# The halo row's value product on GpSimd and a ones matmul, in a fused attention and feed-forward kernel on eight cores

## The edit

The fourth value tile of chunk 1 goes. The halo row's gelu values, one for each key, are copied to `hg` (128 x 32). GpSimd multiplies each key block of `V_sb` by them, a scalar for each partition, and adds up the 32 products in `hsum`, in columns of `gT` that chunks of three tiles leave free. The 32 steps (`halo_sum`) are strewn between the residual adds: eight behind the last one of chunks 1, 2 and 3, two behind each other one from chunk 2 on. In chunk 4 (`HV`) VectorE splits `hsum` into two bf16 parts, and four matmuls with a 128 x 128 matrix of ones add them up over the partitions into a `ps_o` buffer, with every row the halo row; statistics, scaling and residual add of that tile are as before, in chunk 5. The halo's square sum is now made with the same ones matrix. The core of the diff:

```diff
-NT = [n + (c == HALO) for c, n in enumerate(TILES)]
+HV = 4
+N1 = [n + (c == HALO) for c, n in enumerate(TILES)]
+NT = [n + (c == HV) for c, n in enumerate(TILES)]
...
-        ones = sb(ctx, "ones", [128, 2], BF16)
+        ones = sb(ctx, "ones", [128, 128], BF16)
+        hg = sb(ctx, "hg", [128, NSB], F32)
+        hhi, hlo = [tmp[i].bitcast(BF16) for i in range(2)]
+            hsum, hprod = [gT.bitcast(F32).rearrange("p (s k) -> p s k", k=256)[:, :, o:o + 32]
+                           for o in (224, 192)]
...  # pool_program
-            for n in range(BASE[-1]):
-                residual(n)
+            def halo_sum(s):
+                V_s = V_sb[:, s * D:(s + 1) * D].rearrange("p (s k) -> p s k", k=32)
+                if s == 0:
+                    pool.wait_ge(s_hg, 1)
+                if s >= 2:
+                    pool.wait_ge(s_hsum, s - 1)
+                pool.tensor_scalar(out=hsum if s == 0 else hprod, in0=V_s,
+                                   scalar1=hg[:, s:s + 1], scalar2=None, op0=ALU.mult
+                                   ).then_inc(s_hprod, 1)
+                pool.wait_ge(s_hprod, s + 1)
+                if s > 0:
+                    pool.tensor_tensor(out=hsum, in0=hsum, in1=hprod, op=ALU.add
+                                       ).then_inc(s_hsum, 1)
+            todo = iter(range(NSB))
+            for c in range(NCH - 1):
+                for t in range(NT[c]):
+                    residual(BASE[c] + t)
+                    last = t == NT[c] - 1
+                    if HALO <= c < HV + (not last) and (last or c > HALO):
+                        for s in itertools.islice(todo, 8 if last else 2):
+                            halo_sum(s)
...  # pe_program
+            def halo_values(bank):
+                pe.wait_ge(s_hhl, 1)
+                for h in range(2):
+                    pe.matmul(bank[:, h * 512:(h + 1) * 512], ones,
+                              hhi[:, h * 512:(h + 1) * 512], start=True, stop=False)
+                    i = pe.matmul(bank[:, h * 512:(h + 1) * 512], ones,
+                                  hlo[:, h * 512:(h + 1) * 512], start=False, stop=True)
+                i.then_inc(p_o, 1)
...
+                    if w == TILES[c]:
+                        halo_values(ps_o[n % 2])
+                        continue
...  # dve_program
+            def halo_g():
+                dve.wait_ge(s_gel, NSB * (HALO + 1))
+                col = gT.rearrange("p (s k) -> p s k", k=512)[:, :, COLS[HALO] - 1:COLS[HALO]]
+                dve.tensor_copy(out=hg.rearrange("p (s k) -> p s k", k=1), in_=col
+                                ).then_inc(s_hg, 1)
+            def halo_hi_lo():
+                dve.wait_ge(p_l2, HV + 1)
+                dve.wait_ge(s_hsum, NSB - 1)
+                dve_hi = hhi.rearrange("p (s k) -> p s k", k=32)
+                dve_lo = hlo.rearrange("p (s k) -> p s k", k=32)
+                stepped(dve.tensor_copy(out=dve_hi, in_=hsum))
+                dve.tensor_tensor(out=dve_lo, in0=hsum, in1=dve_hi, op=ALU.subtract
+                                  ).then_inc(s_hhl, 1)
...
                     if w == 0:
                         l2_rows(c)
+                        if c == HALO:
+                            halo_g()
+                        if c == HV:
+                            halo_hi_lo()
```

More of the change, by code:

```diff
@@ L5 @@
 from contextlib import ExitStack
+import itertools
 F32 = mybir.dt.float32
@@ L23 @@
 HALO = 1
+HV = 4
 NCH = len(TILES)
 FIRST = [sum(TILES[:c]) for c in range(NCH)]
-NT = [n + (c == HALO) for c, n in enumerate(TILES)]
+N1 = [n + (c == HALO) for c, n in enumerate(TILES)]
+B1 = [sum(N1[:c]) for c in range(NCH)]
+NT = [n + (c == HV) for c, n in enumerate(TILES)]
 BASE = [sum(NT[:c]) for c in range(NCH)]
@@ L36, in ln1_during @@
         return []
-    of = {0: [0, 1], 1: [2, 3] if NT[c] == 3 else [2], 2: [] if NT[c] == 3 else [3]}
-    return [i for i in of.get(w, []) if i < NT[c + 1]]
+    of = {0: [0, 1], 1: [2, 3] if TILES[c] == 3 else [2], 2: [] if TILES[c] == 3 else [3]}
+    return [i for i in of.get(w, []) if i < N1[c + 1]]
 LPAD = 16
@@ L70, in ln1T_upto @@
     def ln1T_upto(n, slot):
-        return sum(1 for k in range(NT[0], n + 1) if k % 2 == slot)
+        return sum(1 for k in range(N1[0], n + 1) if k % 2 == slot)
     def ln2_upto(n, slot):
@@ L104, in build_program @@
         s_y, s_yst = sem("gated"), sem("out_scale")
+        s_hprod = sem("halo_product")
+        s_hg, s_hsum, s_hhl, s_hl2 = (sem("halo_g"), sem("halo_sum"), sem("halo_hilo"),
+                                      sem("halo_l2"))
         s_n1, s_gel, s_evt, s_yat, s_n2 = (sem("ln1_rows"), sem("gelu"), sem("transposed_out"),
@@ L119, in build_program @@
         sto = [sb(ctx, f"sto_{i}", [128, 24], F32) for i in range(2)]
-        l2e = sb(ctx, "l2e", [128, 4], F32)
+        l2e = sb(ctx, "l2e", [128, 5], F32)
         xr = [sb(ctx, f"xr{i}", [128, D], F32) for i in range(2)]
@@ L176, in load_xa @@
             def load_xa(c, i):
-                n = BASE[c] + i
+                n = B1[c] + i
                 if n >= 2:
@@ L225, in load_lnT @@
                                        ).then_inc(s_lnT[c % 2], 16)
-            for i in range(2, NT[0]):
+            for i in range(2, N1[0]):
                 load_xa(0, i)
@@ L250, in sp_program @@
                         transpose_ln1(c + 1, i)
-                        if i + 2 < NT[c + 1]:
+                        if i + 2 < N1[c + 1]:
                             load_xa(c + 1, i + 2)
@@ L307, in residual @@
                                    ).then_inc(s_x1, 1)
-            for n in range(BASE[-1]):
-                residual(n)
+            def halo_sum(s):
[19 more added lines that the diff above has]
+                            halo_sum(s)
+            assert next(todo, None) is None
             pool.wait_ge(p_s, NSB * NCH)
@@ L361, in square_sums @@
                 pe.wait_ge(s_hl, c + 1)
-                for t in range(NT[c]):
-                    o = 128 * t if t < TILES[c] else COLS[c] - 128
+                for t in range(TILES[c]):
+                    o = 128 * t
                     pe.matmul(ps_s[use % 3][:, t:t + 1], hi[:, o:o + 128], ones[:, 0:1],
@@ L367, in square_sums @@
                                   start=False, stop=True)
-                i.then_inc(p_l2, 1)
+                if c == HALO:
+                    pe.matmul(ps_s[use % 3][:, t + 1:t + 2], ones, hi[:, COLS[c] - 1:COLS[c]],
+                              start=True, stop=False)
+                    i = pe.matmul(ps_s[use % 3][:, t + 1:t + 2], ones,
+                                  lo[:, COLS[c] - 1:COLS[c]], start=False, stop=True)
+                i.then_inc(p_l2, 1)
+            def halo_values(bank):
[6 more added lines that the diff above has]
+                i.then_inc(p_o, 1)
             pe.wait_ge(s_ident, 1)
@@ L376, in pe_program @@
                 else:
-                    pe.wait_ge(s_l1T[0], 16 * ln1T_upto(BASE[c] + NT[c] - 1, 0))
-                    pe.wait_ge(s_l1T[1], 16 * ln1T_upto(BASE[c] + NT[c] - 1, 1))
+                    pe.wait_ge(s_l1T[0], 16 * ln1T_upto(B1[c] + N1[c] - 1, 0))
+                    pe.wait_ge(s_l1T[1], 16 * ln1T_upto(B1[c] + N1[c] - 1, 1))
                 for s in range(NSB):
@@ L382, in pe_program @@
                     n = BASE[c] + w
-                    o = 128 * w if w < TILES[c] else COLS[c] - 128
+                    o = 128 * w
                     if n >= 2:
                         pe.wait_ge(s_yat, n - 1)
+                    if w == TILES[c]:
+                        halo_values(ps_o[n % 2])
+                        continue
                     for s in range(NSB):
@@ L453, in ln1_rows @@
                 if n >= 2:
-                    if n - 2 < NT[0]:
+                    if n - 2 < N1[0]:
                         act.wait_ge(p_tr, n - 1)
@@ L495, in act_program @@
                     act.wait_ge(p_s, c * NSB + s + 1)
+                    if c == HALO + 1 and s == 0:
+                        act.wait_ge(s_hg, 1)
+                    if c == HV + 1 and s == 0:
+                        act.wait_ge(s_hhl, 1)
                     act.activation(out=gT[:, s * 512:s * 512 + COLS[c]],
@@ L499, in act_program @@
                     if c > 0 and s == 4:
-                        attn_rows(c - 1, NT[c - 1] - 1)
+                        attn_rows(c - 1, TILES[c - 1] - 1)
+                    if c == HV + 1 and s == 6:
+                        attn_rows(HV, TILES[HV])
                     if c > 0 and s == 13:
-                        ln2_rows(c - 1, NT[c - 1] - 1)
-                for w in range(NT[c]):
+                        ln2_rows(c - 1, TILES[c - 1] - 1)
+                    if c == HV + 1 and s == 18:
+                        ln2_rows(HV, TILES[HV])
+                for w in range(TILES[c]):
                     if w >= 1:
@@ L599, in attn_stats @@
                 st = stp[n % 2]
+                col = t if t < TILES[c] else 4
                 dve.wait_ge(p_o, n + 1)
```

(21 more changed lines are left out.)

## The computation

```python
def attn(x):                       # x: (4, 8192, 1024); K: (4096, 1024); V: (4096, 1024)
    g  = gelu(x @ K.T)             # exact gelu
    l2 = norm(g, axis=-1, keepdims=True)
    return (g / l2 * sqrt(4096)) @ V

def ffn(x):                        # W_r, W_k, W_v: (1024, 1024)
    x_prev = shift_one_row_down(x) # zero row at the start of a sequence
    xr = mu_r * x + (1 - mu_r) * x_prev
    xk = mu_k * x + (1 - mu_k) * x_prev
    return sigmoid(xr @ W_r.T) * (square(relu(xk @ W_k.T)) @ W_v.T)

x = x + layernorm(attn(layernorm(x)))
x = x + layernorm(ffn(layernorm(x)))
```

## Baseline

| | before |
|---|---|
| median of 3 runs | 1348.95 us (1340.13 to 1353.2) |
| the profiled execution's own time | 1338.67 us |
| span of its slowest core | 1337.6 us (eight cores: 1327.3 to 1337.6) |
| TensorE busy | 1243.5 us, 93% of the span |
| VectorE busy | 923.3 us, 69% |
| ScalarE busy | 424.0 us, 32% |
| GpSimd busy | 170.5 us, 13% |
| chain that ended last | TensorE 87%, DMA 6%, VectorE 4% |
| TensorE waits for ScalarE's `yb` (last chunk) | 30.8 us, once |

### Profiler output for the unedited kernel

The page is one execution under the profiler, slowest core; times in us unless marked ns, Lnnn a source line. Parts: engine busy times, 40 slices in busy tenths (PEclk is TensorE's granted clock), DMA queues, the critical chain, the costliest instruction groups (busy, mean ns, idle before and its releaser), DMA issues.

```text
span 1337.6 us, 20165 instructions; the slowest of 8 cores (1327.3 to 1337.6 us)
## 1 busy us (share of the span) xinstructions
PE 1243.5 (93%) x6050; PEld 588.5 (44%) x6050; DVE 923.3 (69%) x2230; ACT 424.0 (32%) x584; POOL 170.5 (13%) x94
## 2 busy tenths in 40 slices
PE   0699999999999999999999999997399999999996
PEld 0244454464554644444444444443143444444442
DVE  2476587487686877876875876780668778777745
ACT  1332242242322423323322422330133444434442
POOL 2000100100101001011001001100021122221122
PEclk9999999999999999999999999999699999999998
DMA  9997322212214133033123203109345454244231
GB/s 173 197 176 150 91 88 72 99 44 79 111 15 127 49 95 110 9 95 118 40 68 100 86 25 118 72 15 170 84 113 165 123 131 145 108 128 127 95 127 63
DMA packets 95451, 133.99 MB, mean 100 GB/s; under 512 B 67552, under 2 KB 67552, under 8 KB 92528
## 3 DMA queue, kind: packets, MB, share of 16 engines
q1 hardware_dynamic: 92176, 109.64, 27.5%
q0 software_dynamic: 3168, 23.07, 10.3%
HBM read 97.53 MB, written 42.21 MB: 104 GB/s over the span
## 4 chain that ended last, share of the span: by engine, by line
PE 87%; DMA 6%; DVE 4%; issue 1%; ACT 1%; DVEq 0%; another core or an unknown queue 0%; POOL 0%; SPq 0%; ACTq 0%; POOLq 0%
PE ps_s L352 33%; PE ps_o L396 30%; PE ps_r L428 8%; PE ps_v L442 8%; PE ps_k L412 7%; DMA lnT<-ln2d 4%; DMA xa<-xin 2%; DVE xrT L682 1%; DVE xkT L682 1%; DVE diff L664 0%; DVE st L583 0%; DVE st L582 0%; DVEq L555 0%; POOL x1b L321 0%
## 5 line engine op out<-in xcount | busy, mean ns | idle before, releaser
L396 PE MATMUL ps_o<-V_sb,gT 128*128 128x512 bf16 x2112 | 462.6, 381 | 33.6 <-ACT yb L474 30.8
L352 PE MATMUL ps_s<-ln1T,K_sb 128*128 128x512 bf16 (+2 forms) x2304 | 445.8, 356 | 1.4 <-ACT ln1T L463 1.4
L396 PEld LDWEIGHTS ps_o<-V_sb,gT 128*128 128x128 bf16 x2112 | 206.7, 98 | 283.4 <-issue 39.2
L352 PEld LDWEIGHTS ps_s<-ln1T,K_sb 128*128 128x128 bf16 x2304 | 225.7, 98 | 220.3 <-issue 3.5
L496 ACT ACTIVATE gT<-ps_s 128x512 bf16<-128x512 f32 (+2 forms) x288 | 158.3, 550 | 271.8 <-PE ps_s L352 271.7
L631 DVE TENSOR_TENSOR tmp<-gT 128x512 f32<-128x512 bf16 (+2 forms) x279 | 188.1, 676 | 53.7 <-ACT gT L496 34.1
L306 POOL TENSOR_TENSOR yb<-yb,xr 128x1024 f32<-128x1024 f32 x33 | 79.2, 2399 | 863.0 <-ACT yb L474 863.0
L639 DVE TENSOR_TENSOR acc<-acc,tmp 128x512 f32<-128x512 f32 (+2 forms) x279 | 177.0, 634 | 0.9
L428 PE MATMUL ps_r<-Wr_sb,xrT 128*128 128x512 bf16 x512 | 117.4, 383 | 3.0 <-ACT tb L542 3.0
L442 PE MATMUL ps_v<-Wv_sb,kaT 128*128 128x512 bf16 x512 | 115.7, 379 | 0.0
L412 PE MATMUL ps_k<-xkT,Wk_sb 128*128 128x512 bf16 x512 | 112.0, 379 | 1.2 <-ACT rl L523 1.2
(11 more groups left out here) (68 smaller groups left out, 622.3 us busy)
## 6 DMA issues: line engine op xcount, KB each, us to landing
xa<-xin SPq DMA_DIRECT2D x32, 512.0 KB, 5.0
xr<-xin SPq DMA_DIRECT2D x32, 512.0 KB, 4.3
x1s<-yb SPq DMA_DIRECT2D x32, 512.0 KB, 2.9
x1b<-x1s SPq DMA_DIRECT2D x32, 512.0 KB, 3.4
out<-x1b SPq DMA_DIRECT2D x32, 512.0 KB, 2.7
ln2d<-ln2b SPq DMA_DIRECT2D x33, 256.0 KB, 2.1
K_sb<-kT POOLq DMA_DIRECT2D x8, 1024.0 KB, 37.8
V_sb<-vv POOLq DMA_DIRECT2D x8, 1024.0 KB, 89.6
```

Of the source, the lines that this page charges most:

```text
L352: i = pe.matmul(ps_s[use % 3][:, 0:COLS[c]], K_sb[:, o + d * 512:o + d * 512 + 128], ln1T[:, d * 512:d * 512 + COLS[c]], start=(d == 0), s ...
L396: i_ = pe.matmul(ps_o[n % 2][:, h * 512:(h + 1) * 512], gT[:, s * 512 + o:s * 512 + o + 128], V_sb[:, s * D + h * 512:s * D + (h + 1) * 51 ...
```

## Forecast, written ahead of the run

TensorE was taken to bound the chunks where the change acts. Waits of 60 to 87 us against 13 saved gave 47 to 74 us slower; taking the lower part, 52, it predicted 1401 us, range 1355 to 1440.

## Timing with the edit

New time over old: 1.0411, so slower.

The changed kernel takes 1402.27 us (median of 4 runs, 1400.37 to 1405.41), the kernel before 1348.95 (median of 3). The comparison gives a ratio of 1.0411, 95% interval 1.0355 to 1.0468, so 4% slower. In some executions one die or some pairs of cores ran at a lower mean clock and took longer; medians and ratios here are of the other executions unless the text says otherwise.

A forecast was written before the change was run, and what follows sets the result against it.

The forecast's parts named there:

- The saving, 13 us: Halo row's value tile: 64 matmuls, 13.9 us, give way to four against ones, 0.9 us, on the path setting the end.
- The hold-up by adds: A VectorE instruction reading two SBUF tensors stands still while GpSimd's add runs; eight adds of 2.35 us in a burst.
- The hold-up by products: GpSimd's eight products in a burst, each between half an add and a whole one, block VectorE too; burst 28 to 38 us.
- The wait for the square sums: TensorE waits in the middle of its first value tile, 20 to 29 us in each of three chunks, 60 to 87 in all.
- 28 less 3 less 6: Lower end per chunk: burst of 28 us, 3 beside statistics reading a single SBUF tensor, 6 of slack before TensorE takes the sums.
- Within the slack of two output buffers: Two products and sums behind each other residual add hold up statistics between value tiles, but within this slack; no size given.

## Looking back

### Why the prediction was right

The forecast was 1401 us (range 1355 to 1440) and slower by over 1% with a chance of 0.85; measured were 1402.27 us, 4.1% more than before. The main cause is the one that it named: VectorE instructions that read two SBUF tensors stand still while GpSimd adds, VectorE's square sums and statistics come late, and TensorE waits for them: 37.5 us for the square sums on a core without the long low stretch of the clock told of below, where it had not waited for them before. With one GpSimd product and no adds the changed kernel took 1329.46 us (ratio to before 0.9833); with all products and no adds 1343.9; with all adds and two products 1387.7; with everything 1402.27. So 31 products and 31 adds on GpSimd cost 73 us, and the adds alone 58. The parts of the sum fit less well than its total:

- **The saving, 13 us.** The value tile's 64 matmuls at 0.218 us less 0.9 us for four against ones. With one product and no adds the median span of the eight cores was 9 us below that of the kernel before, and the time 21. The step holds for its order of size, and it was on the path.
- **The hold-up by adds** was read from one residual add before the change, behind which a square took 2.42 us in place of 0.56. It holds: in the burst a square behind an add took 2.53 us.
- **The hold-up by products** was mis-sized. The prediction bounded a product between half an add and a whole one, 1.2 to 2.4 us, and let it hold VectorE up for as long as it runs. It runs 2.84 to 3.53 us in the changed kernel, but holds VectorE up for about 0.7. So a burst, eight products and their adds in a row, lasts 45 us, not 28 to 38, and delays the square sums of chunk 2 by 17.8 us (the 6.1 by which they were early before, then 11.7 of wait), not by the 26 to 35 that 20 to 29 us of wait on top of 6 of slack stand for.
- **The wait for the square sums**, 20 to 29 us in each of three chunks, 60 to 87 in all, was 11.7 to 13.0, 37.5 us in all on the core named above (by the prediction's own terms, 28 less 3 less 6, its lower end is 19).
- **"Within the slack of two output buffers"** was the step that failed: the prediction let the two products and adds behind each other residual add, between the value tiles, cost TensorE nothing. On that core TensorE waited 5.0 and 5.7 us for gelu behind the two chunks that have them, not through the buffers but through ScalarE, whose gelu for the next scores stands in its program behind the row scaling that waits for the late statistics. From the square sums to the scores that wait passed 41.2 us with two such steps behind each residual add, 39.1 with one and 35.9 with none. But with none TensorE still waited 2.35 us there, so the late square sums have their share too.
- **The clock** was left out. Before the change the granted clock was 1.00 on all cores from 250 to 900 us. After it, a long wait of TensorE was followed by 4 to 6 us at 0.50, which is the 1.2 GHz level, 2 to 3 us lost each time. On four of the eight cores of the profiled execution there was also a stretch of some 160 us at about 0.81 of 2.4 GHz, between the two levels, some 30 us lost. It belongs to the waits and not to GpSimd's work: one wait of 5 us put by hand into the kernel with one product and no adds brought it on six of eight cores and took the time from 1329.46 to 1363.95 us (on another chip, where the kernel before took 1349.45 us beside 1350.1).

A core without that stretch took 1383.3 us. That is about what 1322 us for the kernel with one product (the median of its cores), 51 us of waits more than that kernel has, and some 12 for five restarts at half clock come to. The other cores without it took up to 1394.5 us, the four with it 1386.4 to 1402.8: they lost 30 us to the clock but waited only 29 to 40 us in place of 52 to 55, so in this kernel the stretch moves the slowest core by much less than 30 us. That the total hit the forecast within 2 us is luck, two errors that met: waits put too high, and a clock cost not foreseen.

The Trainium skill, page "SBUF — State Buffer", section "SBUF: two separate sides", says that a VectorE instruction with two SBUF inputs and a GpSimd instruction that reads SBUF exclude each other, and that the one that comes second is blocked for the whole instruction of the first. The adds agree (2.53 us for 0.56, ending with the add). The products do not: with the products alone, one of 2.84 us held VectorE up for 0.74, and two more VectorE instructions with two SBUF inputs ran at full speed before it ended.

Open are what the bursts cost without the steps between the value tiles (with 12 of the 32 steps, all in bursts, dies that kept their clock took 1341 to 1352 us, but no execution had both dies so) and what decides which cores fall to 0.81, and when.

### What to carry to other kernels

An engine that the profile shows idle is not free if its work holds up one that is close to the critical path: look in the trace for the one place where the two already meet, measure what it does there, and multiply by every new instruction, each kind for itself. Compare the delay with the slack at the next point where TensorE needs the delayed engine, and look also through engines that work in program order (here ScalarE's gelu behind a late row scaling). A wait of TensorE can cost several times its length, through the clock behind it: 5 us cost 34 here, so a change that leaves a few microseconds of new wait may still lose.

### What was not expected of the hardware

GpSimd's product of a bf16 tensor with a scalar for each partition, 128x1024 into f32, took 2.84 to 3.53 us in the changed kernel, more than its add of two f32 tensors of that size (2.35), but held VectorE up for only about 0.7 us of it.

One pause of 5.04 us on TensorE was followed by a granted clock of 0.81 for some 160 us on six cores, and by 1.00 on the two others, in the same execution. The wait of about 30 us before the last chunk's third value tile, in the same execution, was followed by no such stretch, so a longer pause does not bring it by itself. The Trainium skill, page "TensorE: Matmul & The Clock Gate", section "Seeing it yourself", knows a third state of the clock at 13/16, which a whole die takes. The level agrees with the 0.81 here; but cores 4 and 5 had it while 6 and 7 of the same die did not. In the kernel with one product all eight cores ran from 350 to 500 us at 1.00.
